# Cross-attention scores as plain fp32 on 64-row tiles, and both value outputs in one PSUM bank

## Chip, cores and metric

One Trainium2 chip, one core. The metric is the device time of one launch in microseconds. Engines: PE is TensorE (PEld its weight loads), DVE is VectorE, ACT is ScalarE, POOL is GpSimd, SP issues the DMAs of the decoder.

## What is computed

Four attention modules in a row on `x` (16 x 128 x 128, fp32) with a context of 16 x 120 x 64. The third, a decoder of 6 layers over 16 batches, takes nearly all of the time. One layer, cut:

```python
H, D = 16, 64
tn = _ln(t, norm_g, norm_b)
t = _mha(tn, tn, skv, sq, sow, sob, tgt_mask) + t      # self-attention
tn = _ln(t, norm_g, norm_b)
t = _mha(src, tn, ckv, cq, cow, cob, src_mask) + t     # cross-attention, src is the context
tn = _ln(t, pg, pb)
t = t + (jax.nn.relu(tn @ w1 + b1) @ w2 + b2)
...
scores = jnp.einsum('bhqd,bhkd->bhqk', q, k) * D ** (-0.5)
scores = jnp.where(mask[:, None] == 0, -1e9, scores)
attn = jax.nn.softmax(scores, axis=-1)
o = jnp.einsum('bhqk,bhkd->bhqd', attn, v)
```

## The kernel before

The kernel has a front part (the first two modules, and weight products for the decoder's cross-attention), the decoder, and a last part (L3). The decoder is a loop over N = 96 steps, one per layer and batch. A pass `n` holds four stages of different steps: the self-attention projections (qkv) of step n+1, the self-attention (sa) of n, the cross-attention (ca) of n-1 and the feed-forward (ff) of n-2. Each engine runs its own hand-written order of calls through the pass (`body` of each engine); semaphores, waited for by `need` and `held`, tie them together. An engine works strictly in its order, so what stands behind a waiting instruction waits too.

The 16 heads go in four groups of four (g = 0 to 3). For cross-attention the key projection has been multiplied into the query weights ahead (`cq_all`), so a head's keys are the raw context, 64 channels, and all heads share it. A 128-row query tile `cqT[:, p, :]` holds two heads, one on rows 0 to 63 and one on rows 64 to 127. The context lies twice on the partitions (`ctxT`, rows 0 to 63 and 64 to 127).

`set_keys` (POOL, L1343) spreads the context over two column blocks of 120: the product with `own_half` leaves block 0 non-zero on rows 0 to 63 only, and block 1 on rows 64 to 127 only. One matmul over all 128 rows and 240 columns so gives the scores of both heads. The operands are of type fp32r, a rounded form that takes one pass, so each is split in a high and a low part (`keys_high`, `keys_low`, `cqT_high`, `cqT_low`) and three products are added up in one bank, `csc_b` (L1011). The low query part is a subtraction on DVE, `ca_query_low` (L1460), behind the rounded copy `take_ca_query`; the low context part is made once, in the front part on POOL (L577, L579).

The plain fp32 matmuls of the decoder are recorded as two passes each. Four-head groups then go: scores (PE L1011) into the bank, mask and row minimum (DVE L1446), exponential (ACT L1238), reciprocal of the sum (DVE L1466), scaling (POOL L1329), transposes (PE L1044), copy (`take_pT`), values (PE L1056), copy (`take_oT`). Self-attention has the same chain: L999, L1446, L1238, L1329, L1023, L1033. `sa_outputs` (L1033) and `ca_outputs` (L1056) use column tiles: the output goes to partitions `half * D` on, with 64 stationary columns. They write different banks, `pv_b` (bank 4) and `cpv_b` (bank 5). The turned z of the feed-forward norm, `turn(ff, ...)` (L959), goes to `cpv_b` as well.

The order on PE around the lines in question, in one pass: sa_scores(0), turn(ca), ca_project, sa_scores(1), ca_query(0) and (1), sa_scores(2), turn(ff), sa_values(0), **ca_scores(0)**, feed_up (L1081), sa_scores(3), sa_outputs(0), sa_values(1), **ca_scores(1)**, feed_down (L1089), sa_values(2), sa_outputs(1), **ca_scores(2)**, turn(sa), ca_values(0), sa_outputs(2), query(1), sa_values(3), key(0), **ca_scores(3)**, **sa_outputs(3)**, **ca_outputs(0)**, ca_values(1), sa_project (L1066), ca_outputs(1), ca_values(2), key(1), query(0), ca_outputs(2), ca_values(3), value(1), value(0), ca_outputs(3). On ACT the copy of sa_outputs(3), `take_oT(3, sa_now, ...)`, stands behind ca_exps(2) and ahead of the copy of ca_outputs(0).

## Time and profile before

| | us |
|---|---|
| three runs, median (lowest to highest) | 2938.94 (2931.0 to 2942.95) |
| profiled execution, span of the core | 2934.2 |
| busy: PE, PEld | 2868.0, 2345.2 |
| busy: DVE, ACT, POOL | 2021.9, 2124.2, 1326.2 |

The profiled execution's own time is not listed beside its span. The span runs from the first instruction to the last of one execution. Busy shares on PE are of overlapping instructions whose ends are modelled, so what PE does is better read from the starts of its instructions in the order of time.

### The profile page before, as it was taken

The numbers are of one execution on the slowest core, as the hardware profiler recorded it, in microseconds if no ns is written. First come the engines' busy times: TensorE is split into PE (matmuls) and PEld (weight loads), VectorE is DVE, ScalarE is ACT, GpSimd is POOL, SyncE is SP. The second block draws the span as 40 slices with busy tenths as digits, with TensorE's granted clock in tenths as the row PEclk, the third lists the DMA queues.
The fourth block names the chain that finished last, engine by engine and source line by source line (L and its number), as shares of the span: only waits on it lengthen the run. The fifth ranks groups of instructions, "written<-read, shape, count | busy, mean of one in ns | idle before, by whom it ended". The sixth has DMA issues, their size and how long they took to land. (4 is left out here: it accounts for less than half of the span.)

```text
span 2934.2 us, 77376 instructions
## 1 busy us (share of the span) xinstructions
PE 2868.0 (98%) x22096; PEld 2345.2 (80%) x22096; DVE 2021.9 (69%) x9789; ACT 2124.2 (72%) x8121; POOL 1326.2 (45%) x2155
## 2 busy tenths in 40 slices
PE   7699999999999999999999999999999999999997
PEld 5578888888888888888888888888888888888876
DVE  4476767767676777767677776767777676767764
ACT  2377777777777777777777777777777777777773
POOL 2344444444444444444444444444444444444441
PEclk9899999999999999999999999999999999999997
DMA  6400000100000010000000000010000010000000
GB/s 151 108 2 0 0 0 0 37 16 0 0 0 0 21 31 0 0 0 0 21 31 0 0 0 0 0 42 11 0 0 0 0 37 16 0 0 0 0 0 15
DMA packets 55345, 39.60 MB, mean 13 GB/s; under 512 B 20140, under 2 KB 49940, under 8 KB 55316
## 3 DMA queue, kind: packets, MB, share of 16 engines
q1 hardware_dynamic: 55236, 38.75, 4.7%
q10 hardware_dynamic: 80, 0.49, 0.1%
q8 instruction: 15, 0.25, 0.0%
q14 instruction: 14, 0.11, 0.0%
HBM read 31.89 MB, written 1.05 MB: 11 GB/s over the span
## 5 line engine op out<-in xcount | busy, mean ns | idle before, releaser
L1329 POOL TENSOR_TENSOR L_c_probs<-L_c_probs,L_c_part 128x480 f32<-128x480 f32 x384 | 378.9, 987 | 590.3 <-DVE L_c_part L1466 590.3
L1238 ACT ACTIVATE L_probs<-L_masked,L_least 128x128 f32<-128x128 f32 x1536 | 597.8, 390 | 58.0 <-DVE L_least L1446 49.5
L1238 ACT ACTIVATE L_c_probs<-L_c_masked,L_c_least 128x120 f32<-128x120 f32 x1536 | 583.1, 385 | 3.2 <-DVE L_c_least L1446 3.1
L1329 POOL TENSOR_TENSOR L_probs<-L_probs,L_part 128x512 f32<-128x512 f32 x384 | 399.1, 1039 | 291.7 <-DVE L_part L1466 291.7
L999 PE MATMUL bank<-L_kT,L_qT 128*128 128x256 f32 x1536 | 413.0, 391 | 3.9 <-DVE L_least L1446 3.8
L1446 DVE CUSTOM_DVE_ANT_0 L_masked<-bank,L_sa_mask_now 128x128 f32<-128x128 f32 x1536 | 352.0, 283 | 85.9 <-PE bank L999 83.5
L1446 DVE CUSTOM_DVE_ANT_0 L_c_masked<-bank,L_ca_mask_now 128x120 f32<-128x120 f32 x1536 | 337.4, 274 | 78.1 <-PE bank L1011 75.1
L1412 DVE COPY L_kT<-bank 64x512 f32<-64x512 f32 x384 | 264.5, 689 | 151.2 <-PE bank L966 145.1
L999 PEld LDWEIGHTS bank<-L_kT,L_qT 128*128 128x128 f32 x1536 | 262.1, 190 | 66.7 <-issue 39.5
L1238 ACT ACTIVATION_READ_ACCUMULATOR L_c_probs<-L_c_masked,L_c_least 128x1 f32 x1536 | 293.7, 191 | 0.0
L1238 ACT ACTIVATION_READ_ACCUMULATOR L_probs<-L_masked,L_least 128x1 f32 x1536 | 287.0, 187 | 0.0
L1220 ACT ACTIVATE L_qT<-bank 128x512 f32<-128x512 f32 x192 | 114.6, 597 | 211.3 <-PE bank L966 197.8
L1033 PE MATMUL bank<-L_pT,L_v 128*64 128x128 f32 x3072 | 252.5, 285 | 0.3 <-ACT L_oT L1220 0.3
L1044 PEld LDWEIGHTS bank<-ident,L_c_probs 128*120 128x120 f32 x1536 | 163.3, 137 | 111.5 <-issue 109.7
L1056 PE MATMUL bank<-L_c_pT,L_ctx_vals 120*64 120x256 f32 x1536 | 246.6, 399 | 3.9 <-ACT L_c_pT L1220 2.1
L1011 PE MATMUL bank<-L_keys_high,L_cqT_high 128*128 128x240 f32 x768 | 248.1, 323 | 0.9 <-DVE L_c_least L1446 0.6
L1044 PE MATMUL bank<-ident,L_c_probs 128*120 128x128 f32 x1536 | 245.8, 283 | 0.2 <-POOL L_c_probs L1329 0.2
L1023 PE MATMUL bank<-ident,L_probs 128*128 128x128 f32 x1536 | 236.4, 277 | 1.6 <-ACT L_pT L1220 1.6
L1033 PEld LDWEIGHTS bank<-L_pT,L_v 128*64 128x64 f32 x3072 | 159.8, 136 | 76.4 <-issue 64.6
L966 PE MATMUL bank<-L_sa_tnT,L_wq 128*128 128x128 f32 x1536 | 213.7, 282 | 1.3 <-DVE L_kT L1412 0.7
L1011 PE MATMUL bank<-L_keys_high,L_cqT_low 128*128 128x240 f32 x768 | 211.2, 275 | 0.0
L1011 PE MATMUL bank<-L_keys_low,L_cqT_high 128*128 128x240 f32 x768 | 211.0, 275 | 0.0
(177 smaller groups left out, 6270.1 us busy)
## 6 DMA issues: line engine op xcount, KB each, us to landing
comb_q<-in_caqT SPq DMA_DIRECT2D x6, 512.0 KB, 4.9
comb_o<-in_L_xattn_ca_ow SPq DMA_DIRECT2D x6, 512.0 KB, 5.7
L_wk<-in_sa_k SPq DMA_DIRECT2D x6, 512.0 KB, 3.2
L_wq<-in_L_xattn_sa_q SPq DMA_DIRECT2D x6, 512.0 KB, 4.3
L_wv<-in_sa_v SPq DMA_DIRECT2D x6, 512.0 KB, 5.7
L_sa_wo<-in_L_xattn_sa_ow SPq DMA_DIRECT2D x6, 512.0 KB, 3.3
L_cq<-L_cq_all SPq DMA_DIRECT2D x6, 512.0 KB, 2.9
L_co<-L_co_all SPq DMA_DIRECT2D x6, 512.0 KB, 2.9
```

Of the source, the lines that this page charges most:

```text
L966: last = nc.tensor.matmul(out[:, j * S:(j + 1) * S], weights[:, c * 128:(c + 1) * 128], rhs, start=True, stop=True)
L999: last = nc.tensor.matmul(sc_b[:, j * 2 * S:(j + 1) * 2 * S], qT[:, p, :], kT[:, p, :, :], start=True, stop=True)
L1011: last = nc.tensor.matmul(csc_b[:, j * 2 * SC:(j + 1) * 2 * SC], q[:, p, :], k[:, :, :], start=(i == 0), stop=(i == 2))
L1023: last = nc.tensor.transpose(pt_b[:, j * S:(j + 1) * S], probs[g % 2][:, j, :], ident[:, :])
L1033: last = nc.tensor.matmul(pv_b[half * D:(half + 1) * D, (j // 2) * S:(j // 2 + 1) * S], v[:, h * D:(h + 1) * D], pT[g % 2][:, j, :], start ...
L1044: last = nc.tensor.transpose(cpt_b[0:SC, j * S:(j + 1) * S], c_probs[g % 2][:, j, :], ident[:, :])
L1056: last = nc.tensor.matmul(cpv_b[half * D:(half + 1) * D, 0:2 * S], ctx_vals[:, :], pairs[:, :, half, :], start=True, stop=True)
L1220: need, lambda out, in_, scale=1.0: nc.scalar.activation(out, in_, ACT.Copy, scale=scale))
L1238: last = nc.scalar.activation(probs[g % 2][:, j, :], masked[g % 2][:, j, :], ACT.Exp, bias=least[:, h:h + 1], scale=-1.0, accum_out=total[ ...
L1329: nc.gpsimd.tensor_tensor(probs[g % 2][:, :, :], probs[g % 2][:, :, :], bcast(part[:, g * GH:(g + 1) * GH], [S, GH, w]), ALU.mult).then_in ...
L1412: return nc.vector.tensor_copy(out, in_)
L1446: last = nc.vector.tensor_tensor_reduce(out=masked[g % 2][:, j, :], in0=bank[:, j * w:(j + 1) * w], in1=mask[:, :], scale=1.0, scalar=3e38 ...
```

## The change

The cross-attention scores are computed from plain fp32 operands: `keys` (128 x 120, the context as it lies twice on the partitions) and `cqT`. For each pair of heads two matmuls take the place of three: one on rows 0 to 63, into `csc_b`, and one on rows 64 to 127, into `odd_b`. That takes bank 5, so the outputs of both attentions (and the turned z of the feed-forward norm) share bank 4, `pv_b`, with waits that keep them apart. The rounding, the low parts, `own_half` and their semaphores go. The mask step reads its four heads from two banks.

```diff
-        self.ctxT_low = sb("L2_ctxT_low", [128, B, SC])
...
+                sp.wait_ge(upper_in, 16)
...
-                low = ahead.ctxT_low
-                nc.gpsimd.tensor_copy(low[:, :, :].bitcast(F32R), ctxT[:, :, :]).then_inc(high_done, 1)
-                pool.wait_ge(high_done, 1)
-                nc.gpsimd.tensor_tensor(low[:, :, :], ctxT[:, :, :], low[:, :, :], ALU.subtract).then_inc(low_done, 1)
...
-        keys_high, keys_low = (buf(f"keys_{k}", [128, 2, SC], F32R) for k in ("high", "low"))
+        keys = buf("keys", [128, SC])
...
-        cqT_high, cqT_low = (buf(f"cqT_{k}", [128, NP, S], F32R) for k in ("high", "low"))
+        cqT = buf("cqT", [128, NP, S])
...
-        sc_b, csc_b, pt_b, cpt_b, pv_b, cpv_b = banks[0:6]
+        sc_b, csc_b, pt_b, cpt_b, pv_b, odd_b = banks[0:6]
+        cpv_b = pv_b
...
-                            parts = ((cqT_high, keys_high), (cqT_high, keys_low), (cqT_low, keys_high))
-                            for i, (q, k) in enumerate(parts):
-                                last = nc.tensor.matmul(csc_b[:, j * 2 * SC:(j + 1) * 2 * SC], q[:, p, :], k[:, :, :],
-                                                        start=(i == 0), stop=(i == 2))
+                            for half, bank in enumerate((csc_b, odd_b)):
+                                rows = slice(half * D, (half + 1) * D)
+                                last = nc.tensor.matmul(bank[:, j * SC:(j + 1) * SC], cqT[rows, p, :], keys[rows, :],
+                                                        start=True, stop=True)
...
+                        if g == 0:
+
+                            need(coT_ready[NG - 1], ca_now - 1)
+                        if g == 0 and run_ff:
+                            need(ff.tnT_ready, ff_now)
                         for j in range(GH):
                             h, half = g * GH + j, j % 2
                             last = nc.tensor.matmul(pv_b[half * D:(half + 1) * D, (j // 2) * S:(j // 2 + 1) * S],
...
+                        if g == 0 and run_sa:
+
+                            need(oT_ready[NG - 1], sa_now)
                         need(coT_ready[(g - 1) % NG], ca_now if g else ca_now - 1)
                         pairs = c_pT[g % 2][:, :, :].rearrange("k (j e) q -> k j e q", e=2)
...
-                    copy(cqT_high[:, 4 * i:4 * i + 4, :], pj[i][:, :].rearrange("p (c q) -> p c q", c=4)).then_inc(cq_high_ready[i], 1)
+                    copy(cqT[:, 4 * i:4 * i + 4, :], pj[i][:, :].rearrange("p (c q) -> p c q", c=4)).then_inc(cq_ready[i], 1)
...
-                        for keys, part in ((keys_high, ctxT), (keys_low, ctxT_low)):
-                            last = nc.gpsimd.tensor_tensor(keys[:, :, :], part[:, bass.ds((n - 1) % B, 1), :].to_broadcast([128, 2, SC]),
-                                                           bcast(own_half[:, :], [128, 2, SC]), ALU.mult)
-                        last.then_inc(keys_set, 1)
+                        nc.gpsimd.tensor_copy(keys[:, :], rows_of((n - 1) % B, ctxT)).then_inc(keys_set, 1)
...
-                        mask(g, ca_now, csc_done, csc_b, ca_mask_now, ca_mask_set, c_masked, c_least, cexp_done, cmasked_done, SC)
+                        places = [(csc_b, odd_b)[j % 2][:, j // 2 * SC:(j // 2 + 1) * SC] for j in range(GH)]
+                        mask(g, ca_now, csc_done, places, ca_mask_now, ca_mask_set, c_masked, c_least, cexp_done, cmasked_done, SC)
...
-                        nc.vector.tensor_tensor(cqT_low[:, 4 * i:4 * i + 4, :], pj[i][:, :].rearrange("p (c q) -> p c q", c=4),
-                                                cqT_high[:, 4 * i:4 * i + 4, :].bitcast(F32), ALU.subtract).then_inc(cq_ready[i], 1)
...
-                    if run_ca:
-                        ca_query_low(0)
...
-                    if run_ca:
-                        ca_query_low(1)
```

The first pair of the new waits stands in `sa_outputs`, the third in `ca_outputs`.

## Rows read from the trace of the kernel before

**Rows 1.** The page, part 1: busy us, share of the span, instructions of each engine.

```profile
PE 2868.0 (98%) x22096; PEld 2345.2 (80%) x22096; DVE 2021.9 (69%) x9789; ACT 2124.2 (72%) x8121; POOL 1326.2 (45%) x2155
```

**Rows 2.** Busy time in one stretch: length, PE, PEld, DVE, ACT, POOL, PE clock, DMA.

```profile
600.00:1200.00 600.00, 600.00 (x4689) 491.34 (x4689) 426.10 (x2101) 454.72 (x1743) 282.23 (x463) 1.00 0.03 8
```

**Rows 3.** Waits, 600 to 2400 us: waiter, released by, us in all, times, longest.

```profile
PEld bank L959 <- DVE L_ff_z L1435: 24.0, 63, 0.4
```

**Rows 4.** Groups by line, GpSimd: busy us, mean ns, idle before.

```profile
L1343 POOL TENSOR_TENSOR L_keys_high<-ctxT,L_own_half 128x240 fp32r<-128x240 f32 x96 | 56.3, 586 | 0.0
```

**Rows 5.** Timeline, PE, ca_scores(1) and its neighbour: start us, duration us, instruction.

```profile
1500.88 0.36 PE L1011 MATMUL bank<-L_keys_high,L_cqT_high 128*128 128x240 f32 x1
1501.08 0.27 PE L1011 MATMUL bank<-L_keys_low,L_cqT_high 128*128 128x240 f32 x1
...
1501.53 0.28 PE L1011 MATMUL bank<-L_keys_high,L_cqT_low 128*128 128x240 f32 x1
1501.64 0.38 PE L1089 MATMUL bank<-L_w,L_hid 128*128 128x128 f32 x2
```

**Rows 6.** Timeline, PE and PEld, narrow windows at the column tiles of L1033.

```profile
1499.88 0.14 PEld L1033 LDWEIGHTS bank<-L_pT,L_v 128*64 128x64 f32 x2 [0.33 <-issue]
...
1502.86 0.27 PE L1023 MATMUL bank<-ident,L_probs 128*128 128x128 f32 x1
1503.06 0.33 PE L1033 MATMUL bank<-L_pT,L_v 128*64 128x128 f32 x2
...
1503.06 0.66 PE L1033 MATMUL bank<-L_pT,L_v 128*64 128x128 f32 x8
```

**Rows 7.** Timeline, PE, front part: into the 64-row mode and on.

```profile
63.82 0.27 PE L345 MATMUL bank<-front_qT,front_kT 128*120 128x128 f32 x1
64.02 0.67 PE L329 MATMUL bank<-ctxT,L_wk 64*128 64x480 f32 x1
...
64.53 0.56 PE L329 MATMUL bank<-ctxT,L_wk 64*128 64x480 f32 x1
64.93 1.03 PE L333 MATMUL bank<-L_wv,ctxT 64*120 64x128 f32 x8
```

**Rows 8.** Timeline, PE, the first two of ca_scores(2), behind column tiles.

```profile
1503.65 0.38 PE L1011 MATMUL bank<-L_keys_high,L_cqT_high 128*128 128x240 f32 x1
1503.86 0.28 PE L1011 MATMUL bank<-L_keys_low,L_cqT_high 128*128 128x240 f32 x1
```

**Rows 9.** Timeline, PE: transposes, then sa_outputs(3) to sa_project.

```profile
1502.53 0.60 PE L1023 MATMUL bank<-ident,L_probs 128*128 128x128 f32 x4
...
1508.75 0.66 PE L1033 MATMUL bank<-L_pT,L_v 128*64 128x128 f32 x8
1509.24 0.60 PE L1056 MATMUL bank<-L_c_pT,L_ctx_vals 120*64 120x256 f32 x4
1509.77 0.65 PE L1044 MATMUL bank<-ident,L_c_probs 128*120 128x128 f32 x4
1510.26 1.95 PE L1066 MATMUL bank<-L_sa_wo,L_oT 128*128 128x128 f32 x16
```

**Rows 10.** Timeline, DVE and PE, around turn(ff) and ca_scores(0).

```profile
1524.14 0.99 DVE L1435 TENSOR_SCALAR L_ff_z<-t_all,L_ff_mv,L_ff_rstd 128x128 f32 x1 [0.18 <-issue]
1525.06 0.68 DVE L1460 TENSOR_TENSOR L_cqT_low<-bank,L_cqT_high 128x512 fp32r<-128x512 f32 x1
...
1525.19 0.33 PE L959 MATMUL bank<-ident,L_ff_z 128*128 128x128 f32 x1
...
1525.79 0.38 PE L1011 MATMUL bank<-L_keys_high,L_cqT_high 128*128 128x240 f32 x1
```

**Rows 11.** Timeline, ACT: the end of ca_exps(2) and take_oT(3).

```profile
1509.23 0.20 ACT L1238 ACTIVATION_READ_ACCUMULATOR L_c_probs<-L_c_masked,L_c_least 128x1 f32 x1
1509.45 0.38 ACT L1220 ACTIVATE L_oT<-bank 128x256 f32<-128x256 f32 x1
```

**Rows 12.** Timeline, POOL, front part: the cast of the context.

```profile
30.85 1.78 POOL L577 CAST L_ctxT_low<-ctxT 128x1920 fp32r<-128x1920 f32 x1 [14.49 <-DMA ctxT<-in_ctxT]
```

More of the change, by code:

```diff
@@ L521, in front @@
         zeroed, made, masks_ready = sem("ident_zeroed", ctx), sem("ident_made", ctx), sem("masks_ready", ctx)
-        upper_in, high_done, low_done = sem("upper_context_loaded", ctx), sem("high_done", ctx), sem("low_done", ctx)
+        upper_in = sem("upper_context_loaded", ctx)
         NS = l0.STAGES + l1.STAGES
@@ L715, in decoder @@
         cq_all, co_all = ahead.cq_all, ahead.co_all
-        ctxT_low = ahead.ctxT_low
         sa_wo, sa_ob = buf("sa_wo", [128, NP, E]), buf("sa_ob", [128, E])
@@ L723, in decoder @@
         sa_mask_now, ca_mask_now = buf("sa_mask_now", [S, S]), buf("ca_mask_now", [S, SC])
-        keys_high, keys_low = (buf(f"keys_{k}", [128, 2, SC], F32R) for k in ("high", "low"))
+        keys = buf("keys", [128, SC])
         ctx_vals = buf("ctx_vals", [SC, CD])
-        own_half = buf("own_half", [128, 2])
         qT, kT = buf("qT", [128, NP, S]), buf("kT", [128, NP, 2, S])
@@ L766, in decoder @@
         load = [sem(f"load_{k}") for k in ("qkv", "so", "cq", "co", "ff")]
-        halves_ready = sem("halves_ready")
         zeros_done, const_done, l3_in = sem("zeros_done"), sem("const_done"), sem("l3_loaded")
@@ L779, in decoder @@
         k_ready = [[sem(f"sa_k_ready{i}_{half}") for half in range(2)] for i in range(2)]
-        cq_done, cq_high_ready, cq_ready = (
-            [sem(f"ca_{k}{i}") for i in range(2)] for k in ("q_done", "q_high_ready", "q_ready"))
+        cq_done, cq_ready = ([sem(f"ca_{k}{i}") for i in range(2)] for k in ("q_done", "q_ready"))
         o_done, co_done = sem("sa_o_done"), sem("ca_o_done")
@@ L1392, in body @@
                         rstd(ca, sa_now)
-                pool.wait_ge(halves_ready, 3)
                 run(pool, body)
@@ L1398, in _ @@
             def _(dve):
-                nc.vector.memset(own_half[:, :], 0.0).then_inc(halves_ready, 1)
-                dve.wait_ge(halves_ready, 1)
-                for half in range(2):
-                    nc.vector.memset(own_half[half * D:(half + 1) * D, half:half + 1], 1.0).then_inc(halves_ready, 1)
                 dve.wait_ge(const_done, 1)
@@ L1436, in centre, with mask @@
                                                 ALU.subtract, ALU.mult).then_inc(st.z_done, 1)
-                    def mask(g, now, done, bank, mask, mask_set, masked, least, exps, ready, w):
+                    def mask(g, now, done, places, mask, mask_set, masked, least, exps, ready, w):
                         held(done[g], now)
@@ L1445, in mask @@
                             h = g * GH + j
-                            last = nc.vector.tensor_tensor_reduce(out=masked[g % 2][:, j, :], in0=bank[:, j * w:(j + 1) * w], in1=mask[:, :],
+                            last = nc.vector.tensor_tensor_reduce(out=masked[g % 2][:, j, :], in0=places[j], in1=mask[:, :],
                                                                   scale=1.0, scalar=3e38, op0=ALU.add, op1=ALU.min,
@@ L1451, in sa_mask_ @@
                     def sa_mask_(g):
-                        mask(g, sa_now, sc_done, sc_b, sa_mask_now, sa_mask_set, masked, least, exp_done, masked_done, S)
+                        places = [sc_b[:, j * S:(j + 1) * S] for j in range(GH)]
+                        mask(g, sa_now, sc_done, places, sa_mask_now, sa_mask_set, masked, least, exp_done, masked_done, S)
                     def ca_mask_(g):
-                        mask(g, ca_now, csc_done, csc_b, ca_mask_now, ca_mask_set, c_masked, c_least, cexp_done, cmasked_done, SC)
-                    def ca_query_low(i):
-                        need(cq_high_ready[i], ca_now)
-                        nc.vector.tensor_tensor(cqT_low[:, 4 * i:4 * i + 4, :], pj[i][:, :].rearrange("p (c q) -> p c q", c=4),
-                                                cqT_high[:, 4 * i:4 * i + 4, :].bitcast(F32), ALU.subtract).then_inc(cq_ready[i], 1)
+                        places = [(csc_b, odd_b)[j % 2][:, j // 2 * SC:(j // 2 + 1) * SC] for j in range(GH)]
+                        mask(g, ca_now, csc_done, places, ca_mask_now, ca_mask_set, c_masked, c_least, cexp_done, cmasked_done, SC)
                     def over(g, now, exps, total, part, done):
```

## Prediction

> **What bounds the kernel now.** I read the page's busy shares first: PE 98%, PEld 80%, ScalarE 72%, VectorE 69%, GpSimd 45% [rows 1]. A busy PE may still hide gaps, because the tail of one matmul (0.27 us) covers a pause up to the next. So the second view is the stretch 600 to 1200 us: PE is busy for all of 600.00 us there, at full granted clock, while VectorE and ScalarE are busy for 426 and 455 us [rows 2]. The third is the list of waits from 600 to 2400 us. PE or its weight load waited on another engine once per pass, for L_ff_z, 24.0 us over 63 waits, 0.38 us each [rows 3] and nothing else of any size. The 63 passes give the period: 1800/63 = 28.6 us per pass of the decoder loop. So PE's own instruction stream sets the time, in program order. A microsecond that the change adds to that stream in a pass comes out whole, and work taken from VectorE or GpSimd gives nothing unless PE was waiting for it. There are 96 passes with a cross-attention stage (set_keys writes L_keys_high 96 times, once per pass [rows 4]).
>
> The fourth view is the order of matmuls in time, where the starts matter and the durations don't. The six products of one ca_scores call run in full-array mode: the second starts at 1501.08, the sixth at 1501.53, L1089 behind them at 1501.64, so a slot is (1501.64 - 1501.08)/5 = 0.112 to 0.113 us and the six are 0.68 us [rows 5].
>
> **What a block of the new scores costs.** Removed: 24 products per pass, four blocks of 0.68 us. Added: in each block, two head pairs x two halves, which the trace would show as eight 64x120 matmuls, since every plain fp32 matmul here has two records (L1066: eight matmuls, x16 [rows 9]). Each half has its own rows of the array. Nothing in this trace has two row tiles at work at once. The nearest rows are the two column tiles of L1033: two matmuls start within 0.01 us of each other, two weight loads too, and eight take 0.66 us to the end of the last, so starts go in pairs 0.11 us apart [rows 6]. The weight loads here have 128 columns, as in the full-array blocks, and these also step by 0.11 us. I take four pair steps, 4 x 0.111 = 0.44 us. The bounds are 0.44 (fully paired) and 8 x 0.111 = 0.89 us (no pairing at all, as the eight L333 matmuls, all on rows 0 to 63, step by 0.11 us [rows 7]). I stay at the lower end because the column tiles pair both halves of the work.
>
> A change of mode costs extra, and the new blocks change it more often. Into the column tiles: the last L1023 starts at 1502.86 and the first L1033 at 1503.06, 0.20 us where a slot is 0.11 [rows 6]. After a change the first pass also can't preload its weights: L1011 goes from 1503.65 to 1503.86, 0.21 us instead of 0.11 [rows 8]. The row-tiled mode is in this trace too, in the front part: L345 at 63.82, L329 at 64.02, again 0.20; then L329 at 64.53, 0.51 after a first 480-column pass, and L333 at 64.93, 0.40 after the second [rows 7]. So a change costs 0.09 for the drain and 0.106 for the exposed 128-column load, together 0.197 us. Where 64 columns follow, or transposes, the second term is about half (eight L1033 take 0.66 us from their start, and four transposes 0.65 after a change, L1044, against 0.60 without, L1023 [rows 6, 9]), and the change costs 0.145 us. This gives, per block:
> - ca_scores(0), between transposes and L1081: after 0.44 + 0.197 + 0.197 = 0.84. Before 0.68 plus 0.11 that PE lost there waiting for L_cqT_low (written until 1525.74, PE starts the first L1011 at 1525.79 [rows 10]) = 0.79. Change +0.05.
> - ca_scores(1), between transposes and L1089: 0.84 against 0.68. Change +0.16.
> - ca_scores(2), after the column tiles of sa_outputs(1), before a transpose: before 0.68 + 0.197 = 0.88; after 0.44 + 0.197 + 0.145 = 0.79. Change -0.09.
> - ca_scores(3), between key(0) and the column tiles of sa_outputs(3): before 0.68 + 0.145 = 0.83; after 0.79. Change -0.04.
>
> So at best the score blocks come out at +0.08 us per pass: the 0.24 us each saves in products goes into mode changes.
> The Trainium skill speaks against the change here: its page "TensorEngine Tiling (Array Packing)", section "Key Properties", says that changing the tiling mode, and not just the tile, drains TensorE. The trace agrees, 0.20 us against 0.11. Without that rule's drains the four blocks would come to 4 x 0.44 us, which is the last rival below.
>
> **The shared bank.** sa_outputs(3) and ca_outputs(0) stand directly behind one another in PE's order. Before, they write banks 4 and 5 and don't notice each other: the last L1033 ends at 1509.41, yet the first L1056 pair starts at 1509.24 and the second at 1509.46 (four end 0.60 after the first start and one lasts 0.38) [rows 9]. After, ca_outputs(0) waits for oT_ready[3], ScalarE's copy of the bank that L1033 has only just filled. That copy runs 1509.45 to 1509.83, right behind ca_exps(2), whose last piece ends at 1509.43 [rows 11]. PE restarts 0.06 us after a release: L_ff_z ends at 1525.13, L959 starts at 1525.19 [rows 10]. So the first L1056 pair starts at 1509.89; the load of its weights is exposed (0.05) and its pass takes 0.22, so the second pair starts at 1510.16 instead of 1509.46: +0.70 us. The -0.04 of ca_scores(3) is not added to it, because the copy sits behind ca_exps(2) on ScalarE and can't come earlier; that is what is late next once PE is quicker there. Bounds: 0.60 with no restart and no exposed load, 0.75 if both are a little worse.
> Queued behind the waiting instruction on PE are ca_values(1), sa_project, ca_outputs(1), key(1) and so on: the whole rest of the pass moves by 0.70. Nothing later in PE's stream takes it back. The only later wait, for L_ff_z, hangs on ca_project, which moves too (L1066 to add_out, stats, rstd, centre: PE's own work starts that chain). The other new waits are free: ff.tnT_ready at sa_outputs(0) was waited for by feed_up two blocks earlier, coT_ready[3] is from the pass before, and the last ca_outputs(3) is 10 us old by then.
>
> **Edits with no price.** VectorE loses two L1460 subtractions of 0.68 us per pass; only the first stood before PE, by the 0.11 us already counted. GpSimd loses two 0.59 us products (L1343) for one copy [rows 4]; GpSimd idles before its next work, and if that cover were gone the gain would be at most 0.9 us on an engine at 45%. The front loses a cast of 1.78 us on GpSimd and the subtraction behind it; GpSimd had idled 14.49 us before them, for a DMA [rows 12], and what hides them is that the front's next GpSimd step isn't theirs to hold up. The gain is 0 to -6 us, I take 0. The mask step reads two banks instead of one with the same number of instructions.
>
> **Sum.** Per pass 0.05 + 0.16 - 0.09 + 0.70 = +0.82 us; times 96 is +79 us. The span was 2934.2 us; the time of that same execution isn't shown, and the median of the three runs is 2938.9, 0.16% above the span, so I add to the median: 3018 us, +2.7%. Own bounds: each of the seven counted terms off by 0.05 us in one direction gives +-34 us, so about 2985 to 3052.
>
> **Rivals.**
> 1. The row tiles don't run side by side (the halves are placed apart but serialise, in weight load or in matmul), so the change doesn't do what it says. Each block is 0.44 us longer. Blocks 0 to 2: 0.12 + 3 x 0.444 = 1.45. At ca_scores(3) the copy is now held by PE: sa_outputs(3) ends at 1509.81, copy to 1510.23, second L1056 pair at 1510.55, +1.09. Sum 2.54 x 96 = +244, 3183 us. For it: no row here shows two row tiles together, and the 128-column load alone fills the 0.11 us slot. Against it: the column tiles, where loads and matmuls both pair [rows 6]. Chance 0.13.
> The Trainium skill, "TensorE: Matmul & The Clock Gate", section "Part 3: Packing small matmuls — row/col tiling", says weight loads overlap running matmuls only when the row group differs, and that tiles start some 4 ns apart. By that page rival 1 falls; no run here shows it for row tiles.
> 2. The wait at ca_outputs(0) is absorbed (the other engines catch up so that a later wait of PE shrinks by as much); the blocks alone remain, +0.08 x 96 = +8, 2947 us. For it: PE waits 0.38 us per pass for L_ff_z [rows 3]. Against it: that wait starts from PE's own ca_project and can't shrink. Chance 0.07.
> 3. The other side, faster: changes into and out of the row mode cost nothing. Then blocks 0 to 2 change by -0.34, -0.24 and -0.43, the shared bank keeps its +0.70, sum -0.31 x 96 = -30, 2909 us. It decides from the point where those changes cost under a quarter of 0.197 and 0.145 us. Against it: L345 to L329, 0.20 us, is a change into just this mode [rows 7]. Chance 0.05.
>
> **How the numbers follow.** The forecast has 0.75. The range 2940 to 3080 holds it and rival 2, about 0.82, and leaves out rivals 1 and 3. About 0.5% (15 us) is what a measurement of this kernel can tell from no change. Faster by more: rival 3, 0.05. Within: rival 2 and the low tail, 0.08. Slower: 0.87.
>
> **What would show it.** In the profile after: PE at L1011 as eight 64x120 matmuls starting in pairs 0.11 us apart (rival 1: one by one, a block of 0.9 us); 0.20 us before and behind each block; the gap from L1033 to L1056 of ca_outputs(0) at 0.75 to 0.8 us with ScalarE's L_oT copy as its releaser, 96 times; a period of 29.4 us. The prediction is wrong if that gap is there and the period isn't longer by it, or if the block's length differs from 0.84 us between full-mode neighbours.

## Result and the profile after

| | before | after |
|---|---|---|
| median of the runs, us (lowest to highest) | 2938.75 (2931.0 to 2942.95), 4 runs | 3007.08 (3003.94 to 3009.0), 4 runs |
| profiled execution: own time, span, us | not shown, 2934.2 | 3005.88, 3004.1 |

The ratio is 1.0234, 95% interval 1.0218 to 1.0251: slower by 68 us. The forecast was 3018.

The page of the kernel after, part 1 (answers to [rows 1]) and two groups of its part 5, as line, engine, operation, out<-in, shapes, count | busy, mean ns | idle before it, released by:

```profile
PE 2888.8 (96%) x22864; PEld 2287.6 (76%) x22864; DVE 1903.4 (63%) x9594; ACT 2096.0 (70%) x8121; POOL 1233.2 (41%) x2057
...
L1037 PE MATMUL bank<-L_c_pT,L_ctx_vals 120*64 120x256 f32 x1536 | 251.4, 404 | 59.2 <-ACT L_oT L1201 55.2
...
L984 PE MATMUL bank<-L_keys,L_cqT 64*128 64x120 f32 x3072 | 272.1, 296 | 0.7 <-DVE L_c_least L1419 0.7
```

Every engine is less busy in share than before, and the kernel is slower: that is the picture of a new wait on the bounding engine more than of added work (PE's own busy time rose by 21 us, the span by 70). PE sat idle for 55.2 us in front of L1037 (ca_outputs) on ScalarE's copy L_oT.

Busy time of the kernel after in one stretch (length, PE, PEld, DVE, ACT, POOL, PE clock, DMA), which answers to [rows 2]:

```profile
600.00:1200.00 600.00, 587.92 (x4728) 465.30 (x4729) 388.75 (x1989) 436.35 (x1694) 254.75 (x427) 1.00 0.03 8
```

PE has real gaps now, at full granted clock. The waits of the kernel after, 600 to 2400 us (waiter, released by, us in all, times, longest), answer to [rows 3]:

```profile
PE bank L1037 <- ACT L_oT L1201: 35.6, 62, 0.6
...
PEld bank L932 <- DVE L_ff_z L1408: 16.8, 61, 0.3
```

The new wait is there once per pass, 0.57 us. Unforeseen, the old one has shrunk: 16.8/61 = 0.28 us against 0.38 in [rows 3].

The timeline of PE after (start us, duration us, instruction), from ca_scores(3) to sa_project, answers to [rows 9]:

```profile
1512.79 0.71 PE L984 MATMUL bank<-L_keys,L_cqT 64*128 64x120 f32 x8
1513.43 0.66 PE L1011 MATMUL bank<-L_pT,L_v 128*64 128x128 f32 x8
1514.66 0.65 PE L1037 MATMUL bank<-L_c_pT,L_ctx_vals 120*64 120x256 f32 x4 [0.57 <-ACT L_oT L1201]
1515.25 0.65 PE L1022 MATMUL bank<-ident,L_c_probs 128*120 128x128 f32 x4
1515.74 1.95 PE L1047 MATMUL bank<-L_sa_wo,L_oT 128*128 128x128 f32 x16
```

And ScalarE in the same place, which answers to [rows 11]:

```profile
1513.96 0.19 ACT L1219 ACTIVATION_READ_ACCUMULATOR L_c_probs<-L_c_masked,L_c_least 128x1 f32 x1
1514.14 0.38 ACT L1201 ACTIVATE L_oT<-bank 128x256 f32<-128x256 f32 x1
```

From the start of sa_outputs(3) to that of ca_outputs(0) it is 1514.66 - 1513.43 = 1.23 us, against 0.49 before [rows 9]. The copy ends at 1514.52, and PE follows 0.14 us later. What starts the copy is the end of PE's own L1011, 1513.43 + 0.66 = 1514.09, 0.05 us before it; before, it was the same to 0.01 us (1508.75 + 0.66 = 1509.41 [rows 9], copy at 1509.45 [rows 11]). Where pieces of ca_exps(2) follow each other without a wait, the next starts 0.09 us behind the start of the short L1219 record ahead of it. Here the copy starts 0.18 us behind that record, so ScalarE was free for it 0.08 us earlier.

The pairs of row tiles show in narrow windows of PE's timeline of the kernel after (a window lists what overlaps it):

```profile
1512.79 0.37 PE L984 MATMUL bank<-L_keys,L_cqT 64*128 64x120 f32 x2
...
1512.79 0.49 PE L984 MATMUL bank<-L_keys,L_cqT 64*128 64x120 f32 x4
...
1512.79 0.60 PE L984 MATMUL bank<-L_keys,L_cqT 64*128 64x120 f32 x6
```

Two matmuls start together, the next two 0.21 us later (the first pass can't preload), the others in steps of 0.11: the block is 0.64 us to the next start.

**Where the time went, pass by pass.** From the starts of PE's blocks, as medians over 80 passes, each place is the difference after minus before of the distance from one block's start to the next:

| place | us per pass | forecast |
|---|---|---|
| wait for L_ff_z, in front of turn(ff) | -0.107 | 0 |
| ca_scores(0) with the changes around it | +0.060 | +0.05 |
| ca_scores(1) | +0.157 | +0.16 |
| ca_scores(2) | -0.080 | -0.09 |
| ca_scores(3), up to sa_outputs(3) | -0.041 | not added |
| sa_outputs(3) to ca_outputs(0) | +0.744 | together |
| ca_outputs(0) to ca_values(1) | +0.050 | +0.70 |
| all other blocks | 0.00 | 0 |
| period, 28.550 to 29.329 | +0.779 | +0.82 |

Times 96 that is +75 us. The span grew by 69.9. From the first turn of L_ca_z to the last it is 74.2 us more; the first stands at 148.27 us against 150.48 before, and what follows the last is 2.1 us shorter. Neither of the two can be credited to the change: in the kernels below that are made from the kernel after, the first turn stands anywhere between 143.8 and 151.9 us. Differences of a few us between medians can come from there, so the periods are the better measure.

### The profile page after: what moved, and what is told of

Same layout as the page of the kernel before. It is cut to its first block and busy times, and to the rows that moved or that the text cites. A ratio compares the mean times of both kernels' runs of the same rounds, so it can differ in the third digit from the quotient of the medians.

```text
span 3004.1 us, 78434 instructions
## 1 busy us (share of the span) xinstructions
PE 2888.8 (96%) x22864; PEld 2287.6 (76%) x22864; DVE 1903.4 (63%) x9594; ACT 2096.0 (70%) x8121; POOL 1233.2 (41%) x2057
## 5 line engine op out<-in xcount | busy, mean ns | idle before, releaser
L1219 ACT ACTIVATE L_probs<-L_masked,L_least 128x128 f32<-128x128 f32 x1536 | 595.5, 391 | 51.9 <-DVE L_least L1419 49.4
L1219 ACT ACTIVATE L_c_probs<-L_c_masked,L_c_least 128x120 f32<-128x120 f32 x1536 | 582.7, 385 | 2.4 <-DVE L_c_least L1419 2.4
L1419 DVE CUSTOM_DVE_ANT_0 L_masked<-bank,L_sa_mask_now 128x128 f32<-128x128 f32 x1536 | 352.1, 286 | 128.5 <-PE bank L972 116.1
L1419 DVE CUSTOM_DVE_ANT_0 L_c_masked<-bank,L_ca_mask_now 128x120 f32<-128x120 f32 x1536 | 341.2, 278 | 114.0 <-PE bank L984 111.0
L1037 PE MATMUL bank<-L_c_pT,L_ctx_vals 120*64 120x256 f32 x1536 | 251.4, 404 | 59.2 <-ACT L_oT L1201 55.2
L1219 ACT ACTIVATION_READ_ACCUMULATOR L_c_probs<-L_c_masked,L_c_least 128x1 f32 x1536 | 294.7, 192 | 0.0
L1219 ACT ACTIVATION_READ_ACCUMULATOR L_probs<-L_masked,L_least 128x1 f32 x1536 | 290.8, 189 | 0.0
L984 PE MATMUL bank<-L_keys,L_cqT 64*128 64x120 f32 x3072 | 272.1, 296 | 0.7 <-DVE L_c_least L1419 0.7
L1011 PE MATMUL bank<-L_pT,L_v 128*64 128x128 f32 x3072 | 252.9, 286 | 0.3 <-ACT L_oT L1201 0.3
L984 PEld LDWEIGHTS bank<-L_keys,L_cqT 64*128 64x128 f32 x3072 | 201.2, 186 | 60.9 <-issue 48.7
L1201 ACT ACTIVATE L_c_oT<-bank 128x256 f32<-128x256 f32 x384 | 147.1, 383 | 110.9 <-PE bank L1037 110.9
L1011 PEld LDWEIGHTS bank<-L_pT,L_v 128*64 128x64 f32 x3072 | 160.1, 136 | 76.0 <-issue 64.9
```

What stands on the lines that cost most here:

```text
L984: last = nc.tensor.matmul(bank[:, j * SC:(j + 1) * SC], cqT[rows, p, :], keys[rows, :], start=True, stop=True)
L1011: last = nc.tensor.matmul(pv_b[half * D:(half + 1) * D, (j // 2) * S:(j // 2 + 1) * S], v[:, h * D:(h + 1) * D], pT[g % 2][:, j, :], start ...
L1037: last = nc.tensor.matmul(cpv_b[half * D:(half + 1) * D, 0:2 * S], ctx_vals[:, :], pairs[:, :, half, :], start=True, stop=True)
L1201: need, lambda out, in_, scale=1.0: nc.scalar.activation(out, in_, ACT.Copy, scale=scale))
L1219: last = nc.scalar.activation(probs[g % 2][:, j, :], masked[g % 2][:, j, :], ACT.Exp, bias=least[:, h:h + 1], scale=-1.0, accum_out=total[ ...
L1419: last = nc.vector.tensor_tensor_reduce(out=masked[g % 2][:, j, :], in0=places[j], in1=mask[:, :], scale=1.0, scalar=3e38, op0=ALU.add, op ...
```

## Experiments

All times are medians, beside the kernel before run on the same chip. "Period" is the distance from one L_ca_z turn on PE to the next, a median over 80 passes of the one profiled execution.

**1. The shared bank alone.** The kernel before, three rounded products kept:

```diff
-        sc_b, csc_b, pt_b, cpt_b, pv_b, cpv_b = banks[0:6]
+        sc_b, csc_b, pt_b, cpt_b, pv_b = banks[0:5]
+        cpv_b = pv_b
```

with the three waits that the change added in `sa_outputs` and `ca_outputs`.

> The kernel before with one thing of the change: both attentions' value outputs in bank 4, with the waits that this needs; scores stay three fp32r products. Theory (the bank carries the loss): PE stands before L1056 of ca_outputs(0) until ScalarE's copy L_oT is done, first L1033 to first L1056 goes from 0.49 to 1.23 us and the pass behind it by 0.05, so +0.79 us per pass, 96 passes: 2939 + 76 = 3015 us. Rival (the mode changes of the score blocks carry it, the wait is mostly covered): under 2955 us.

Measured 3012.64 us, ratio 1.0264 (1.0237 to 1.0292), period 29.346. PE's timeline of this kernel:

```profile
1515.35 0.66 PE L1038 MATMUL bank<-L_pT,L_v 128*64 128x128 f32 x8
1516.58 0.65 PE L1063 MATMUL bank<-L_c_pT,L_ctx_vals 120*64 120x256 f32 x4 [0.57 <-ACT L_oT L1227]
```

The same 1.23 us and the same 0.57 of wait. Of the 37 blocks of PE in a pass only two differ in length from the kernel before by more than 0.005 us, by +0.744 and +0.049. So the bank costs 0.79 us per pass, 76 us, by itself, and this alone is as slow as the whole change.

**2. The new scores alone, half of them.** The kernel after without the odd heads' matmuls, so that bank 5 is free for ca_outputs again:

```diff
-        sc_b, csc_b, pt_b, cpt_b, pv_b, odd_b = banks[0:6]
-        cpv_b = pv_b
+        sc_b, csc_b, pt_b, cpt_b, pv_b, cpv_b = banks[0:6]
...
-                            for half, bank in enumerate((csc_b, odd_b)):
+                            for half, bank in enumerate((csc_b,)):
```

and without the added waits. The mask step takes the even heads' scores for the odd ones too.

> The changed kernel with the odd heads' scores left out (their mask step reads the even heads' scores), so that bank 5 is free again for the cross-attention outputs and no wait joins the two attentions. A block is then four 64-row matmuls 0.11 us apart, as long as four pairs, with the same mode changes. Theory: the score part of the change alone costs +0.06 +0.16 -0.08 -0.04 us in the four blocks and gains 0.11 us at L_ff_z, sum about 0.0 per pass: 2938 us, between 2930 and 2946. Rival (the score blocks carry the loss): 3000 us or more.

Measured 2929.43 us, ratio 0.9968 (0.9955 to 0.9981), period 28.507, some 9 us under the middle of what was expected, and just under its lower end. A block with one head of each pair takes 0.632 us, against 0.638 with both: the odd half rides along for nothing, and what sets the block is the even half and the two changes of mode. The -0.107 at L_ff_z, which this kernel has too, was already in the expectation; part 8 follows it up. By the period the kernel gains 0.043 us per pass on the kernel before, 4 us; 0.01 was expected, and four blocks that are 0.006 shorter than with both halves make 0.02 of the rest. The other 5 or 6 us of the gain lie outside the loop, where times scatter by as much.

**3. Both halves on the same rows.** The placement alone is undone, so that the odd head's scores are computed from the even head's rows:

```diff
-                                rows = slice(half * D, (half + 1) * D)
+                                rows = slice(0, D)
```

> The changed kernel with both heads of a pair computed on rows 0 to 63 (the odd head's scores are those of the even one), same banks, same number of matmuls and bytes. Theory (two row tiles run side by side, rival 1 of the prediction is false): the eight matmuls of a block now go one by one, 0.44 us more per block, 1.77 per pass, 3007 + 170 = 3177 us. Rival (the pairs in the trace are only how it is recorded): no change, 3007 us.

Measured 3173.1 us, ratio 1.0801 (1.0771 to 1.0831), period 31.087. PE's timeline of this kernel, two narrow windows and the whole block:

```profile
1526.83 0.37 PE L984 MATMUL bank<-L_keys,L_cqT 64*128 64x120 f32 x1
...
1526.83 0.48 PE L984 MATMUL bank<-L_keys,L_cqT 64*128 64x120 f32 x2
...
1526.83 1.15 PE L984 MATMUL bank<-L_keys,L_cqT 64*128 64x120 f32 x8
1527.91 1.05 PE L1070 MATMUL bank<-L_w,L_hid 128*128 128x128 f32 x7
```

Now they come one by one, and each of the four blocks is 0.44 us longer (0.638 to 1.079): 4 x 0.44 x 96 = 169 us, and 166 were measured. That is rival 1's size of the step; that the kernel after doesn't have it is the side-by-side work of two row tiles, shown.

**4. Plain fp32 without tiles.** All 128 rows and 240 columns, keys spread by `own_half` on GpSimd as before, own banks:

```diff
-                            for half, bank in enumerate((csc_b, odd_b)):
-                                rows = slice(half * D, (half + 1) * D)
-                                last = nc.tensor.matmul(bank[:, j * SC:(j + 1) * SC], cqT[rows, p, :], keys[rows, :],
-                                                        start=True, stop=True)
+                            last = nc.tensor.matmul(csc_b[:, j * 2 * SC:(j + 1) * 2 * SC], cqT[:, p, :], keys[:, :, :],
+                                                    start=True, stop=True)
```

> Plain fp32 without row tiles: keys spread over two blocks of 120 columns as in the kernel before (one part, no rounding), one 128-row fp32 matmul of 240 columns per head pair in one bank, and the two value outputs in their own banks. Theory (a plain fp32 pass takes 2 cycles per column, so 240 columns 0.20 us; four passes 0.81 us against six of 0.113, no change of mode and no shared bank): +0.02 +0.13 +0.13 +0.13 us in the blocks, and 0 or -0.1 at L_ff_z: +0.3 to +0.4 per pass, 2968 to 2978 us. Rival (fewer instructions and no change of mode win): 2930 us or less.

Measured 2962.83 us, ratio 1.0073 (1.0058 to 1.0088), period 28.883, 5 us below the range expected. The period is 0.333 us above that of the kernel before, inside the 0.3 to 0.4 that were expected with L_ff_z counted, so it is the time outside the loop that made the median lower. PE's timeline, ca_scores(1) of this kernel:

```profile
1516.71 0.98 PE L982 MATMUL bank<-L_keys,L_cqT 128*128 128x240 f32 x4
1517.53 1.05 PE L1060 MATMUL bank<-L_w,L_hid 128*128 128x128 f32 x8
```

A pass of 240 columns in plain fp32 takes (1517.53 - 1516.71)/4 = 0.20 us, against 0.113 for a rounded product [rows 5]; four of them 0.82 us against six in 0.68. So plain fp32 by itself makes the block longer. With the row tiles a pass has 120 columns, two passes run side by side, and the eight take 0.44 us; the changes of mode make up the rest of the block.

**5. Covering the bank's wait.** In the kernel after, first on PE alone, sa_outputs(3) ahead of ca_scores(3), so that the copy runs beside the scores:

```diff
+                    if run_sa:
+                        sa_outputs(3)
                     if run_ca:
                         ca_scores(3)
-                    if run_sa:
-                        sa_outputs(3)
```

> The changed kernel with sa_outputs(3) moved ahead of ca_scores(3) in PE's order, so that a block of scores stands between the two writers of bank 4. Theory (ScalarE's order holds the copy: L_oT stands behind ca_exps(2), which ended at 1514.15 against the matmuls' end at 1514.09 in the trace after): PE fills the gap but then still waits for the same copy, the first L1056-type matmul stays where it is, 3007 us within 10. Rival (the copy's own 0.38 us and PE's drain are the whole wait): the gap is covered, -0.65 us per pass, 2945 us.

Measured 2996.52 us, ratio 1.0189 (1.0174 to 1.0205). Only 10.6 us less than the kernel after (0.096 by the period), just past the 10 that were allowed for: ScalarE's own order now holds the copy behind ca_exps(2), and PE still waits. ScalarE's timeline of this kernel:

```profile
1537.32 0.19 ACT L1219 ACTIVATION_READ_ACCUMULATOR L_c_probs<-L_c_masked,L_c_least 128x1 f32 x1
1537.41 0.37 ACT L1201 ACTIVATE L_oT<-bank 128x256 f32<-128x256 f32 x1
```

The copy now starts 0.09 us behind the record ahead of it, as close as ScalarE's records follow each other without a wait. Then ScalarE's order as well:

```diff
+                    if run_sa:
+                        take_oT(3, sa_now, pv_done, pv_b, oT, o_done, oT_ready)
                     if run_ca:
                         ca_exps(2)
-                    if run_sa:
-                        take_oT(3, sa_now, pv_done, pv_b, oT, o_done, oT_ready)
```

> The same, and on ScalarE take_oT(3) moved ahead of ca_exps(2). Theory: now the copy follows the matmuls at once and the score block of 0.64 us covers it. First sa_outputs(3) matmul to first of ca_scores(3) 0.59, from there to ca_outputs(0) 0.64; one more change of mode than in the changed kernel costs 0.1 to 0.15. Sum -0.65 us per pass, 3007 - 62 = 2945 us. Rival (what ScalarE does later, exponentials of group 2 and the copies behind them, comes 1.3 us later and stops PE elsewhere): 2965 us or more, with a new wait of PE before the second ca_outputs.

Measured 2946.08 us, ratio 1.0027 (1.0016 to 1.0038), period 28.693. PE's timeline with the first edit:

```profile
1536.15 0.66 PE L1011 MATMUL bank<-L_pT,L_v 128*64 128x128 f32 x8
1536.73 0.71 PE L984 MATMUL bank<-L_keys,L_cqT 64*128 64x120 f32 x8
1537.92 0.65 PE L1037 MATMUL bank<-L_c_pT,L_ctx_vals 120*64 120x256 f32 x4 [0.48 <-ACT L_oT L1201]
```

and with both:

```profile
1515.95 0.66 PE L1011 MATMUL bank<-L_pT,L_v 128*64 128x128 f32 x8
1516.54 0.71 PE L984 MATMUL bank<-L_keys,L_cqT 64*128 64x120 f32 x8
1517.18 0.65 PE L1037 MATMUL bank<-L_c_pT,L_ctx_vals 120*64 120x256 f32 x4
```

From the scores to ca_outputs(0) it is 1.19 us with one edit and 0.64 with both, and no wait is listed any more. So the wait has two locks. In the kernel after it is PE's own matmuls that hold the copy, and ScalarE's order stands only about 0.1 us behind them: with the first taken away, the second keeps nearly all of the wait. The bank's own way, matmuls, copy and restart, stays as long as it was, 1.23 us from sa_outputs(3) to ca_outputs(0) (1517.18 - 1515.95); ca_outputs(0) starts 0.14 us behind the copy's end here too, and the score block just fills it, with 0.645 us against 0.638 in the kernel after.

**6. A change of mode less.** On top, ca_scores(1) directly behind the column tiles of sa_outputs(0):

```diff
+                    if run_ca:
+                        ca_scores(1)
+                    if run_sa:
+                        sa_values(1)
-                        sa_values(1)
-                    if run_ca:
-                        ca_scores(1)
```

> The same as the last, and ca_scores(1) moved ahead of sa_values(1), so that the 64-row block stands directly behind the column tiles of sa_outputs(0) and one change through full mode goes. Theory: the exit of sa_values(1) into feed_down then costs no change (-0.16 and -0.105), the transposes behind the block expose their load (+0.1): -0.16 us per pass, 15 us under the last, 2930 us, 0.3% under the kernel before. Rival (a change from column to row tiles costs more than one through full mode): no gain over the last.

Measured 2935.65 us, ratio 0.9983 (0.9974 to 0.9992), period 28.573: 0.12 us per pass less than in 5, some 5 us above what was expected. From a median of 2946 it is -10.4 us, and 96 x 0.12 = 11.5.

**7. ca_values(1) in the gap.** The other way to use the wait, in the kernel after:

```diff
-                        ca_outputs(0)
                         ca_values(1)
+                        ca_outputs(0)
```

> The changed kernel with ca_values(1), four transposes, ahead of ca_outputs(0) on TensorE. Theory: ca_outputs(0) is held by ScalarE's copy of the shared bank to the same moment, 1.23 us behind the start of sa_outputs(3), and the transposes now run inside that wait (from 0.54 us behind that start on). They took 0.49 us behind ca_outputs(0); against that sa_project, with 128-column weights, now follows a change of mode (+0.05), and ca_outputs(0) has one ahead of it too, which the wait hides. So -0.38 to -0.44 us per pass, 96 of them, 2966 to 2971 us. Rival 1: the transposes' copy on ScalarE or their input isn't there so early, TensorE waits in front of them instead: 3007. Rival 2: with the transposes gone from behind, ca_outputs(1) and the rest wait for the copy of ca_outputs(0): half of the gain, 2990.

Measured 2974.51 us, ratio 1.0124 (1.0108 to 1.0139), period 28.946, so -0.383. PE's timeline of this kernel:

```profile
1527.56 0.66 PE L1011 MATMUL bank<-L_pT,L_v 128*64 128x128 f32 x8
1528.15 0.65 PE L1022 MATMUL bank<-ident,L_c_probs 128*120 128x128 f32 x4
1528.79 0.65 PE L1037 MATMUL bank<-L_c_pT,L_ctx_vals 120*64 120x256 f32 x4
1529.38 2.05 PE L1047 MATMUL bank<-L_sa_wo,L_oT 128*128 128x128 f32 x16
```

The four transposes stand in the gap, and ca_outputs(0) still comes 1.23 us behind sa_outputs(3) and 0.14 us behind the copy's end, so the copy still sets that moment. What the transposes took behind ca_outputs(0), 0.49 us, is gone, and 0.10 of it comes back at sa_project, which now follows a change of mode with 128-column weights. The median came 3 us above the range that was expected; the period is at its end (-0.38).

**8. The 0.107 us in front of L_ff_z.** Nothing of the change stood before this wait except VectorE's first L1460, and that is issued behind L_ff_z [rows 10]. Either the place of the gone subtractions in VectorE's stream mattered, or their work. Two tiny clears stood in for the two L1460 in the kernel after (one behind `centre(ff, ...)`, one behind `sa_over(2)`):

```diff
                         centre(ff, ff_now, (n - 2) % B)
+                    if run_ca:
+                        nc.vector.memset(scratch[0][:, :], 0.0)
```

> The changed kernel with a tiny memset on VectorE at each of the two places where the subtractions L1460 stood. Before, L_ff_stats started 0.21 us after the t_all sum that it waits for, after the change 0.10. Theory (it hangs on where instructions lie in VectorE's stream): the 0.21 us is back with two instructions in their place, +0.1 us per pass, 3017 us. Rival (it hangs on the work of the subtractions): the gap stays 0.10 us, 3007 us.

Measured 3015.01 us, ratio 1.028 (1.0248 to 1.0311), period 29.433: the 0.1 us is back, but not at the place that was named. The chain starts with the add into t_all and goes over L_ff_stats and L_ff_mv to L_ff_z. VectorE's timeline, before:

```profile
1521.88 0.29 DVE L1488 TENSOR_TENSOR t_all<-bank,L_ca_tb 128x128 f32 x1 [0.57 <-PE bank L1066]
1522.38 0.29 DVE L1424 BATCH_NORM_STATS2 L_ff_stats<-t_all 128x6 f32 x1 [0.21 <-DVE t_all L1488]
1522.76 0.18 DVE L1428 BATCH_NORM_AGGREGATE L_ff_mv<-L_ff_stats 128x2 f32<-128x6 f32 x1
```

after:

```profile
1527.36 0.29 DVE L1457 TENSOR_TENSOR t_all<-bank,L_ca_tb 128x128 f32 x1 [0.87 <-PE bank L1047]
1527.76 0.29 DVE L1397 BATCH_NORM_STATS2 L_ff_stats<-t_all 128x6 f32 x1
1528.14 0.18 DVE L1401 BATCH_NORM_AGGREGATE L_ff_mv<-L_ff_stats 128x2 f32<-128x6 f32 x1
```

and with the two clears:

```profile
1528.09 0.29 DVE L1398 BATCH_NORM_STATS2 L_ff_stats<-t_all 128x6 f32 x1
1528.57 0.18 DVE L1402 BATCH_NORM_AGGREGATE L_ff_mv<-L_ff_stats 128x2 f32<-128x6 f32 x1 [0.19 <-DVE L_ff_stats L1398]
```

A pause of 0.1 us stands in front of L_ff_stats before, in front of L_ff_mv with the clears, and in neither place after (there it stands in front of L_masked, L1419, off this chain). Both clears stand behind this stretch in the body, so they can't reach it through the order of a pass. But four passes of the loop are written out ahead of the repeated one, two of them with cross-attention, so four more instructions stand ahead of the repeated body. That gave the theory of position: the pause belongs to a place in VectorE's instruction stream. Its test leaves the body as it is and puts four clears ahead of the loop, in the kernel after:

```diff
                 dve.wait_ge(const_done, 1)
+                for i in range(4):
+                    nc.vector.memset(scratch[i][:, :], 0.0)
```

> The changed kernel with four tiny clears (128 x 4) on VectorE ahead of the decoder loop, run once; the loop's body is that of the changed kernel, instruction for instruction. Theory (position): a pause of 0.1 us in VectorE's stream sits at a fixed place of the instruction stream, so moving the whole body by four instructions moves the pause to another instruction of the body; with two_idle_dve, where it fell in front of the statistics' second step, as the nearest case, it falls on the chain to L_ff_z again and the period is 29.43 us as there: 3015 us. Rival (content): the pause hangs on what the body holds, and stays off that chain: period 29.33 us, 3007 us, the pause in front of L_masked as in the changed kernel.

Measured 3013.8 us, ratio 1.0264 (1.025 to 1.0278), period 29.433. VectorE's waits of this kernel, 600 to 2400 us:

```profile
DVE L_ff_mv L1404 <- DVE L_ff_stats L1400: 11.9, 61, 0.2
```

Same place and same period as with the two clears in the body, from four instructions that run once. Counted in VectorE's records with its waits, the pause stood in front of the seventh behind L_ff_stats in the kernel after and stands in front of the third here: four records, for four instructions. Then the same four lines in the kernel before:

> The kernel before with the same four tiny clears on VectorE ahead of the decoder loop; the loop's body is untouched. Theory (the 0.1 us that the change won in front of L_ff_z is the position of VectorE's instructions and not the change): in the kernel before the pause falls in front of L_ff_stats; four instructions more ahead of it move it about four records forward, as they did in the changed kernel (from L_masked back to L_ff_mv), which is in front of the add into t_all, where VectorE waits for TensorE by 0.87 us and the pause is hidden. The period falls by 0.1 us to 28.45 us, 2928 us (2926 to 2932). It may fall on the chain again if it moves by less; then 2938. Rival (the change itself had won it, by the gone subtraction L1460 or its semaphore): nothing moves, L_ff_stats starts 0.21 us behind the add as before, 2938 us.

Measured 2925.48 us (2923.32 to 2926.49), the kernel before beside it 2940.8, ratio 0.9947 (0.9934 to 0.9961), period 28.433. The waits of the kernel before have the line

```profile
DVE L_ff_stats L1424 <- DVE t_all L1488: 13.1, 63, 0.2
```

and in the shifted kernel it is gone; its timeline:

```profile
1515.44 0.29 DVE L1491 TENSOR_TENSOR t_all<-bank,L_ca_tb 128x128 f32 x1 [0.58 <-PE bank L1067]
1515.83 0.29 DVE L1427 BATCH_NORM_STATS2 L_ff_stats<-t_all 128x6 f32 x1
```

On PE the turn(ff) comes 0.102 us earlier in the pass, 0.043 of it already in front of sa_scores(2), so the wait that is listed for L_ff_z doesn't get shorter in this one, only earlier. So the 0.107 us that the change won at L_ff_z is no merit of the change: four idle instructions win 0.117 us per pass for the kernel before as well, 11 us of period and 15 us of median. That four instructions ahead of the loop move the pause is shown; what the chip does in it isn't. One rival was not tested by itself: the clears write small new buffers, declared ahead of others, which may move the addresses of those. Against it speaks that two such buffers (the clears in the body) and four (ahead of the loop) put the pause in the same place, while both have four more instructions ahead of the repeated body.

**9. The rest of the wait for L_ff_z.** The version of 6, with sa_values(0) ahead of turn(ff) on PE:

```diff
+                    if run_sa:
+                        sa_values(0)
                     if run_ff:
                         turn(ff, ff_now, cpv_b, coT_ready[NG - 1])
-                    if run_sa:
-                        sa_values(0)
```

> The changed kernel in the order of the joined version (scores and outputs of the same 64-row kind stand side by side on TensorE, ScalarE's copy of sa_outputs(3) ahead of ca_exps(2)), and sa_values(0) moved ahead of turn(ff) on TensorE. Theory: what is left of TensorE's idle time in a pass is the wait for L_ff_z in front of turn(ff); sa_values(0) is four transposes whose input is ready by then, so it fills that wait, and the pass is about 0.1 to 0.3 us shorter than the joined version (28.57 us): 2935.6 less 96 x 0.1 to 0.3, about 2926 (2907 to 2928). The rows to look at: the wait for L_ff_z is gone from the list or under 0.1 us a pass. Rival: ScalarE still serves turn(ff) before the copy of those transposes, so sa_values(0) brings nothing earlier, turn(ff) comes 0.4 us later, feed_up waits for it, and the time is 2936 or up to 2960.

Measured 2926.56 us (2924.96 to 2931.12), ratio 0.9966 (0.9954 to 0.9978), period 28.500. PE's and PEld's waits for L_ff_z are no longer in the list; in their place the weight load of sa_values(0) waits for GpSimd's scaling, in this line of the waits, 600 to 2400 us:

```profile
PEld bank L996 <- POOL L_probs L1311: 12.4, 63, 0.2
```

It gains 0.07 us per pass, under the 0.1 to 0.3 of the theory. The starts show that little more was to be had: in the version of 6, sa_scores(2), which ends at this wait, takes 0.978 us to the next block and sa_scores(0), with no wait behind it, 0.866, so the wait cost PE 0.11 us, though the idle time of the weight loads is listed with 0.28. That the median came to the expected 2926 is therefore partly luck. It is the fastest of the versions with all the new scores, and no faster than the kernel before with four idle instructions (2925.5; period 28.433). Against that one the change, at its best order, is worth nothing.

## Why the prediction was right, and where its sizes were off

The forecast was 3018 us and slower, with the shared bank as the cause; 3007 came. By its steps:

- *The bound.* Right: what was added to PE's stream came out whole. Period +0.779 us x 96 = 75 us, span +70.
- *The row tiles run side by side, four steps of 0.11.* Right; 3 shows what it would be otherwise. The records' starts are 6 to 7 ns apart within a pair (1512.794 and 1512.801). The Trainium skill, "TensorE: Matmul & The Clock Gate", "Part 3: Packing small matmuls — row/col tiling", gives about 4 ns between tiles, and an overlap of weight loads with running matmuls only where the row group differs. Here the distance is a little larger. The loads of a pair start together as well (1512.793 and 1512.799). But in run 3, all on one row group, the second load also starts while the first matmul runs by its record (1526.935, the matmul from 1526.828 to 1527.195, an end that is modelled), so these traces don't bear out the "only". What the two kernels differ in is that the pairs start together.
- *The changes of mode.* Right to 0.01 us in the first three blocks (+0.060, +0.157 and -0.080 against +0.05, +0.16 and -0.09). The Trainium skill, "TensorEngine Tiling (Array Packing)", "Key Properties", has the drain without a price; here a change into full-width operands costs 0.20 us and one into 64-column weights or transposes 0.14.
- *Rival 1* (no side-by-side) fell with 3 and rival 3 (free changes) with the block lengths. *Rival 2* (the wait absorbed) fell with 1: no block behind the wait gives anything back.
- *The shared bank, +0.70.* That PE waits for the copy was right, the term mis-sized: it measured 0.794, outside the bounds of 0.60 to 0.75 that I gave it. The step that failed is "PE restarts 0.06 us after a release": it was read from turn(ff), where a VectorE result is awaited, and here PE starts 0.14 us behind the copy, in this kernel and in each of the nine others that share the bank. The semaphore records of the trace, which the timeline leaves out, show what lies between: behind the release PE's queue first runs a wait instruction of its own (1514.56, 51 ns), and only then the weight load with the next wait (1514.63). In front of turn(ff) the weight load itself waits for L_ff_z, and it starts 0.05 us behind it. That this is what makes the 0.08 us between the two cases was not tested.
- *"The -0.04 of ca_scores(3) is not added"*, because the copy sits behind ca_exps(2), was wrong. PE's own matmuls hold the copy, before and after, with 0.05 us between their end and its start; ScalarE would have been free 0.08 us sooner. So the -0.041 counts in full: in run 1, where that block is as long as before, it is also 1.23 us from sa_outputs(3) to ca_outputs(0), so the wait did not grow by what the block lost. Block and bank together are +0.753 against +0.70. Rival 1's +1.09 for this place did take the copy to be held by PE.
- *Edits with no price.* What was won in the front part can't be told from these runs: the 2.2 us are less than the 8 us by which its length varies between kernels. What had no term at all is the -0.107 us at L_ff_z, 10 us. The step "PE's own work starts that chain" and can't be shortened took the chain's other gaps for fixed, and one of them was not.
- *What would show it.* The eight 64x120 matmuls in pairs, ScalarE's copy as releaser and a period of 29.33 for 29.4 came. The gap from the last L1011 to ca_outputs(0), named as 0.75 to 0.8 us, is 0.85 from start to start (1513.818 to 1514.665), for the same 0.08 us of the restart; the idle time listed for it is 0.57, because the recorded tail of L1011 covers the rest.

The sum came out so close partly by luck. The bank was 0.09 us dearer than forecast and blocks 0 to 2 another 0.02; the -0.04 that was not added and the -0.107 that had no term took more than that back, so the pass came to +0.779 instead of +0.82. The own bounds of +-34 us were counted with seven terms, and the sum has four, which would give +-19. The 4 us of the pass (96 x 0.04), the 5 us outside the loop's period and the median's base account for the 11 us between 3018 and 3007: the sum gave +79, the span +70 and the median +68.

## What to carry to other kernels

Where one engine's own stream is the bound, price an edit by what it puts between two instructions of that engine. A bank shared by two neighbours in that stream costs the whole way writer, copy, writer (1.23 us here where 0.49 had stood, and with it all that the change lost), unless independent work stands between them on the writer and the copy isn't queued behind other work on the copier; both orders had to be moved. To see which of two things holds a copy, compare its start with the ends of both: the one it follows at a constant distance from kernel to kernel holds it. Before crediting a change with half a per cent, shift the instruction streams by a few idle instructions: here that alone moved both kernels, the one up by 0.2% and the other down by 0.5%.

## What was not expected of the hardware

- A pause of 0.10 us per pass in VectorE's stream, constant over the passes, that changes its place, by four records, when four clears are put ahead of the loop: it stands in front of L_ff_stats, of L_ff_mv or of L_masked. Where it falls on the critical chain it costs 0.106 us (after) to 0.117 us (before) per pass.
- PE resumes 0.06 us behind a VectorE result in one place and 0.14 us behind a ScalarE copy in another, with a wait instruction of 51 ns between. The 0.14 (0.143 to 0.145 as medians) is the same in all ten kernels that share the bank.
- One half of a pair of row tiles takes the same time as both, 0.632 and 0.638 us a block, and both on one row group take 1.079.
